# A new order of the work within the bodies of a pipelined Mamba and attention kernel

**Profile.** The page is one execution under the profiler, slowest core; times in us unless marked ns, Lnnn a source line. Parts: engine busy times, 40 slices in busy tenths (PEclk is TensorE's granted clock), DMA queues, the critical chain, the costliest instruction groups (busy, mean ns, idle before and its releaser), DMA issues. The chain is left out here.

```text
span 1798.3 us, 23830 instructions
## 1 busy us (share of the span) xinstructions
PE 1414.1 (79%) x7419; PEld 943.1 (52%) x7419; DVE 1230.9 (68%) x1496; ACT 848.5 (47%) x2062; POOL 214.2 (12%) x68
## 2 busy tenths in 40 slices
PE   3356566888988888888878888788988898888985
PEld 2012243556655555556555656466555665666664
DVE  0399898797869776987769775977688676323220
ACT  1323322544655455644565555645564455445652
POOL 0000030013010320113010300122011301120000
PEclk9868757898999999999999999999999999899996
DMA  3031334344452551544353532446263444344122
GB/s 68 22 126 57 114 91 113 91 106 128 90 105 86 131 131 43 136 103 128 68 127 96 135 95 55 129 109 143 50 141 85 122 99 77 68 90 70 37 42 46
DMA packets 242730, 168.62 MB, mean 94 GB/s; under 512 B 175280, under 2 KB 212384, under 8 KB 242592
## 3 DMA queue, kind: packets, MB, share of 16 engines
q1 hardware_dynamic: 76192, 124.97, 22.6%
q10 hardware_dynamic: 166400, 41.95, 16.9%
HBM read 120.21 MB, written 46.68 MB: 93 GB/s over the span
## 5 line engine op out<-in xcount | busy, mean ns | idle before, releaser
L1120 DVE TENSOR_REDUCE nmax<-S 128x2 f32<-128x512 f32 x256 | 175.6, 686 | 309.9 <-PE S L607 309.6
L524 PE MATMUL Y<-bx,cst 128*128 128x512 f32 x512 | 284.4, 684 | 49.4 <-DVE bx L1017 49.4
L607 PE MATMUL S<-hT,qs 128*128 128x256 f32 x1024 | 288.5, 407 | 36.0 <-DVE qs L1115 36.0
L1010 DVE TENSOR_TENSOR_SCAN bx<-dA,bx 128x1024 f32<-128x1024 f32 x128 | 303.2, 2369 | 13.2
L837 ACT ACTIVATE Pm<-S,nmax 128x256 f32<-128x256 f32 x512 | 236.7, 471 | 91.6 <-DVE nmax L1120 79.3
L744 ACT ACTIVATE dA<-dt,a_neg 128x510 f32<-128x510 f32 x256 | 169.8, 716 | 128.0 <-DVE bx L1010 86.6
L607 PEld LDWEIGHTS S<-hT,qs 128*128 128x128 f32 x1024 | 187.9, 204 | 61.6 <-DVE qs L1115 41.9
L616 PE MATMUL PT<-cst,Pm 128*128 128x128 f32 x1024 | 168.7, 290 | 56.5 <-ACT PTs L844 54.9
L844 ACT ACTIVATE PTs<-PT 128x512 f32<-128x512 f32 x256 | 154.3, 603 | 122.2 <-PE PT L616 65.8
L1169 POOL TENSOR_TENSOR bd<-mixT,cst 128x2048 f32<-128x2048 f32 x32 | 132.6, 4143 | 580.5 <-DVE mixT L1076 365.3
L524 PEld LDWEIGHTS Y<-bx,cst 128*128 128x128 f32 x512 | 109.2, 221 | 174.8 <-issue 122.4
(11 more groups left out here) (124 smaller groups left out, 1522.9 us busy)
## 6 DMA issues: line engine op xcount, KB each, us to landing
Bb<-bc_rows SPq DMA_DIRECT2D x64, 512.0 KB, 4.6
Cb<-bc_rows SPq DMA_DIRECT2D x64, 512.0 KB, 5.9
mixed_rows<-V SPq DMA_DIRECT2D x64, 256.0 KB, 2.2
v<-mixed_rows ACTq DMA_DIRECT2D x64, 256.0 KB, 6.3
attn_rows<-attn SPq DMA_DIRECT2D x64, 256.0 KB, 2.5
A2b<-attn_rows ACTq DMA_DIRECT2D x64, 256.0 KB, 6.5
proj_rows<-V SPq DMA_DIRECT2D x32, 256.0 KB, 2.1
P<-proj_rows ACTq DMA_DIRECT2D x32, 256.0 KB, 6.5
```

The source lines that it names most:

```text
L524: last = nc.tensor.matmul(Y[m][:, :], ident, bx[:, c % 3, j, :], start=(c < 2 and j == 0), stop=(c >= NCH - 2 and j == 1))
L607: last = nc.tensor.matmul(S[i % 2][:, it * L:(it + 1) * L], qs[:, i // 2 % 2, i % 2, it * P:(it + 1) * P], hT2[:, s * L:(s + 1) * L], star ...
L1010: nc.vector.tensor_tensor_scan(flat, dA[:, c % 2].rearrange("p j s t -> p (j s t)"), flat, 0.0, ALU.mult, ALU.add).then_inc(s_scan.sem, 1)
L1120: nc.vector.tensor_reduce(nmax[:, i % 2, :], S[i % 2][:, :].rearrange("p (i j) -> p i j", i=2), AX.X, ALU.max, negate=True).then_inc(s_mx. ...
```

**Starting point.**

| | before |
|---|---|
| median of 3 runs | 1792.11 us (1789.67 to 1795.54) |
| the profiled execution, its time | 1800.12 us |
| its span | 1798.3 us |
| PE busy | 1414.1 us (79%) |
| DVE busy | 1230.9 us (68%) |
| ACT busy | 848.5 us (47%) |
| POOL busy | 214.2 us (12%) |
| granted TensorE clock, mean | 0.906 |

**Task.**

```python
h = _layernorm(x) * (1 + ca) + sa
x = x + ga * mamba(h)          # conv of 4, silu, h_t = dA_t * h_(t-1) + dBx_t over 256 steps, y = C_t . h_t
h = _layernorm(x) * (1 + cb) + sb
w, sel = top_k(x @ Ws, 2)                    # per token and head, of 8 experts
v = sum over e of mix_v[e] * (x @ Wv[e])     # mix_v = sigmoid(w) on the two chosen
probs = softmax(q * scale @ k)               # 16 heads of 256 x 256 for each sequence
res = sum over h, e of mask_o[e] * (probs @ v) @ Wo[e]
x = x + gb * res
```

**Change tried.** Three things move in the plan. The scan's chunks start every 1.75 slots (rounded down to half slots) from slot 1.5, where they started every 1.625 slots (rounded down to whole slots) from slot 2.5. The ranking and what follows it is stretched: its seven steps lie in slots 8.5 to 14.5 (6.5 to 9.5 before) and the eight mixing products in slots 17.5 to 26 (13.5 to 20.5 before). The expert products (`z`) and the output projection of a pair's first sequence go from slots 23.5 to 28 of one body to slots 0.5 to 6.5 of the next. The output projection is emitted as two steps of eight matmuls. A wait for the spread mask is added ahead of the transposition of the output's mixing weights, since both sequences' masks are now nearer to each other.

```diff
+        def fills(time, *step):
+            plan(time, step, scalar=time + 0.5)
...
+        fills(7.0, "A0", "gates", 0)
+        fills(7.5, "A0", "gates", 1)
+        for j in range(4):
+            fills(8.0 + j, "A0", "values", j)
+            plan(9.0 + j, ("A0", "keep", j))
+        for d, t in enumerate((8.5, 9.5, 11.0, 12.0, 13.0, 13.5, 14.5), 1):
+            plan(t, ("A0", "rank", d))
+        plan(15.0, ("A0", "top2"), scalar=9.0)
+        plan(14.0, ("A0", "refetch"))
+        plan(15.5, ("A0", "turn"))
+        plan(16.0, ("A0", "spread", 0))
+        for rc, (t0, t1) in enumerate(((17.5, 18.5), (20.0, 21.0), (22.5, 23.5), (25.0, 26.0))):
+            fills(t0, "A0", "mix", rc, 0)
+            fills(t1, "A0", "mix", rc, 1)
...
+        plan(28.5, ("A0", "fetch", 0))
...
+        plan(19.0, ("A2a", "read", 0))
+        plan(27.0, ("A2a", "spread", 0))
+        plan(1.5, ("A2b", "attn", 1), sync=8.0)
+        for j, t in enumerate((0.5, 1.0, 2.5, 3.5)):
+            fills(t, "A2b", "z", 0, j)
+        plan(4.5, ("A2b", "read", 1))
+        plan(4.0, ("A2b", "spread", 1))
+        plan(5.5, ("A2b", "out_first", 0))
+        plan(6.5, ("A2b", "out", 0), vector=7.0, sync=7.5)
         for j in range(4):
...
-            plan(6.5 + j, ("A2b", "z", 1, j), scalar=7.0 + j)
-        plan(5.0, ("A0", "gates", 0), scalar=5.5)
-        plan(5.5, ("A0", "gates", 1), scalar=6.0)
-        plan(10.5, ("A2b", "out", 1))
-        for d in range(1, NE):
-            plan(6.0 + d / 2, ("A0", "rank", d))
-        plan(10.0, ("A0", "top2"), scalar=7.0)
...
-        for rc in range(4):
-            t = 13.5 + 2 * rc
-            plan(t, ("A0", "mix", rc, 0), scalar=t + 0.5)
-            plan(t + 1, ("A0", "mix", rc, 1), scalar=t + 1.5)
...
-        for j in range(4):
-            plan(23.5 + j, ("A2a", "z", 0, j), scalar=24.0 + j)
-            plan(21.0 + j, ("M0", "project", j), vector=21.0 + j)
-        plan(28.0, ("A2a", "out", 0), vector=28.5)
...
+            fills(8.5 + j, "A2b", "z", 1, j)
+        plan(12.0, ("A2b", "out_first", 1))
+        plan(13.0, ("A2b", "out", 1), vector=13.5, sync=14.0)
...
         for c in range(NCH):
-            t = 2.5 + (13 * c) // 8
+            t = 1.5 + (7 * c // 2) / 2
             plan(t, ("M1", "chunk", c), vector=t + 1.5)
             plan(t + 2.5, ("M1", "times_c", c))
-            plan(t + 4.5 if c < NCH - 1 else 31.0, ("M1", "sum", c))
+            plan(t + 4.0, ("M1", "sum", c))
...
-                elif name == "out":
-                    s = a[0]
-                    fill(b, s_o1, lag, s + 1)
-                    pe.wait_ge(s_zs.sem, s_zs.at(k, 4 * s + 4))
-                    for bb in range(2):
-                        for e in range(NE):
+                elif name in ("out_first", "out"):
+                    s, bb = a[0], int(name == "out")
+                    if bb == 0:
+                        fill(b, s_o1, lag, s + 1)
+                        pe.wait_ge(s_zs.sem, s_zs.at(k, 4 * s + 4))
+                    for e in range(NE):
...
+                    if bb == 1:
+                        last.then_inc(s_res.sem, 1)
...
                     dve.wait_ge(s_mo.sem, s_mo.at(k, s + 1))
+                    dve.wait_ge(s_bdo.sem, s_bdo.at(k, s))
                     nc.vector.transpose(moT[:, :, :].rearrange("p r e -> p e r"), mo[:, :, :]).then_inc(s_moT.sem, 1)
```

More of the change, by code:

```diff
@@ L254, in build @@
         plan(3.5, ("M2", "scale"))
[L255 to L264, removed]
@@ L265, in build @@
-        plan(1.0, ("A2a", "fetch", 1))
-        plan(4.5, ("M2", "transpose"), scalar=5.0)
-        plan(4.5, ("A2b", "spread", 1))
-        for j in range(4):
-            plan(6.5 + j, ("A2b", "z", 1, j), scalar=7.0 + j)
-        plan(5.0, ("A0", "gates", 0), scalar=5.5)
-        plan(5.5, ("A0", "gates", 1), scalar=6.0)
-        plan(10.5, ("A2b", "out", 1))
-        for d in range(1, NE):
-            plan(6.0 + d / 2, ("A0", "rank", d))
-        plan(10.0, ("A0", "top2"), scalar=7.0)
-        for j in range(4):
-            plan(7.0 + j, ("A0", "values", j), scalar=7.5 + j)
@@ L291, in build @@
-        plan(24.0, ("A0", "fetch", 0))
+        fills(4.5, "M2", "transpose")
+        fills(7.0, "A0", "gates", 0)
[8 more added lines that the diff above has]
+        plan(15.5, ("A0", "turn"))
@@ new lines, in build @@
+        plan(16.0, ("A0", "spread", 0))
+        for rc, (t0, t1) in enumerate(((17.5, 18.5), (20.0, 21.0), (22.5, 23.5), (25.0, 26.0))):
+            fills(t0, "A0", "mix", rc, 0)
+            fills(t1, "A0", "mix", rc, 1)
+            plan(t0 + 1.0, ("A0", "put", rc, 0))
+            plan(t1 + 1.0, ("A0", "put", rc, 1))
+            if rc < 3:
+                plan(t1 + 0.5, ("A0", "spread", rc + 1))
+        plan(28.5, ("A0", "fetch", 0))
+        plan(1.0, ("A2a", "fetch", 1))
+        for part, t in enumerate((5.0, 9.0, 14.0, 17.0)):
+            fills(t, "A2a", "face", 0, part)
+            plan(t + 1.0, ("A2a", "store", 0, part))
@@ new lines, in build @@
+        for part, t in enumerate((22.0, 26.5, 30.0)):
+            fills(t, "A2a", "face", 1, part)
+            plan(t + 1.0, ("A2a", "store", 1, part))
+        fills(0.0, "A2b", "face", 1, 3)
+        plan(1.0, ("A2b", "store", 1, 3))
+        plan(18.0, ("A2a", "attn", 0))
+        plan(19.0, ("A2a", "read", 0))
[3 more added lines that the diff above has]
+            fills(t, "A2b", "z", 0, j)
@@ L292, in build @@
+        plan(4.5, ("A2b", "read", 1))
+        plan(4.0, ("A2b", "spread", 1))
+        plan(5.5, ("A2b", "out_first", 0))
+        plan(6.5, ("A2b", "out", 0), vector=7.0, sync=7.5)
+        for j in range(4):
+            fills(8.5 + j, "A2b", "z", 1, j)
+        plan(12.0, ("A2b", "out_first", 1))
+        plan(13.0, ("A2b", "out", 1), vector=13.5, sync=14.0)
         plan(16.0, ("M0", "norm"))
         plan(17.0, ("M0", "scale"))
-        plan(18.5, ("M0", "transpose"), scalar=19.0)
-        plan(18.0, ("A2a", "attn", 0))
@@ L307, in build @@
-        plan(22.5, ("M0", "conv", 0), vector=21.5)
-        plan(23.5, ("M0", "silu", 0))
-        plan(25.0, ("M0", "conv", 1), vector=24.5)
+        fills(18.0, "M0", "transpose")
+        for j, t in enumerate((19.0, 20.5, 21.5, 23.0)):
+            plan(t, ("M0", "project", j), scalar=t + 0.5, vector=t + 0.5)
+        plan(21.0, ("M0", "conv", 0), scalar=22.5)
+        plan(23.0, ("M0", "silu", 0))
+        plan(24.0, ("M0", "conv", 1), scalar=25.0)
         plan(26.0, ("M0", "silu", 1))
-        plan(27.5, ("M0", "xdbl"))
@@ L312, in build @@
-        plan(28.5, ("M0", "dt", 0))
-        plan(29.5, ("M0", "dt", 1))
-        plan(30.5, ("M0", "log"))
+        plan(27.0, ("M0", "xdbl"), scalar=27.5, sync=28.0)
+        plan(28.5, ("M0", "dt", 0), scalar=29.0, vector=29.5)
+        plan(29.5, ("M0", "dt", 1), scalar=30.0, vector=30.5)
+        plan(31.0, ("M0", "log"))
         for c in range(NCH):
-            t = 2.5 + (13 * c) // 8
+            t = 1.5 + (7 * c // 2) / 2
             plan(t, ("M1", "chunk", c), vector=t + 1.5)
             plan(t + 2.5, ("M1", "times_c", c))
-            plan(t + 4.5 if c < NCH - 1 else 31.0, ("M1", "sum", c))
+            plan(t + 4.0, ("M1", "sum", c))
@@ L579, in step @@
                     last.then_inc(s_of.sem, 1)
-                elif name == "out":
-                    s = a[0]
-                    fill(b, s_o1, lag, s + 1)
-                    pe.wait_ge(s_zs.sem, s_zs.at(k, 4 * s + 4))
-                    for bb in range(2):
-                        for e in range(NE):
[L586 to L589, removed]
+                elif name in ("out_first", "out"):
[4 more added lines that the diff above has]
+                    for e in range(NE):
+                        last = nc.tensor.matmul(X[:, bb * P:(bb + 1) * P],
+                                                zT[:, 8 * e + 4 * bb:8 * e + 4 * bb + 4, :].rearrange("p g r -> p (g r)"),
+                                                wo_t[:, e, :], start=(e == 0), stop=(e == NE - 1))
+                    if bb == 1:
+                        last.then_inc(s_res.sem, 1)
             def project_q(k, n):
```

**After the run.** The kernel now needs 5.0% more time.

The changed kernel takes 1885.85 us (median of 4, 1879.84 to 1889.45) against 1793.82 us for the kernel before in the same comparison: ratio 1.0497, 95% interval 1.0434 to 1.0559. It is slower by 92 us.

The account below looks back on a forecast made before the run. No engine is full, so crowding bounds a body: DVE is late in some slots, PE in others. From 1792 us, 28 us saved over seven bodies and 8 us added at the end gave 1772 us, range 1738 to 1806 us.

Parts of the forecast that it names:

- The change removes almost no work and adds none that counts ... It moves work.: Whole kernel: the change only moves work; the one addition, a second wait inside the head's merge, is already met.
- 28 us that seven bodies were to save: Seven bodies between hand-overs: each was to save 4 us, 28 us in all.
- 3 us back for each body from the spread ranking: Ranking over seven slots instead of four, chunks never neighbouring: most of 4.7 us excess between row maxima returns, 3 us.
- 1 us more: End of a body takes a chunk's end, and expert products leave slots where PE is late: 1 us a body saved.
- the other side: Slots 0 to 5 crowded through one PSUM bank: 3 us a body lost, 1821 us with the tail; slower given 0.24.
- 1805 us: Same crowding in slots 0 to 5, but the ranking gives half of its part back: about 1805 us instead of 1821.
- two chunks never in neighbouring slots: Scan chunks in a body: their new spacing, with the ranking spread, was to help win back 3 us.
- DVE's empty end ... now takes a chunk's end: End of a body, where DVE waits 3.5 us for ScalarE: filling it was part of the 1 us gain.
- I add 8 us: End of the kernel: last read starts only after four expert products, 8.8 us, little hidden by a store; 8 us added.

**Why the prediction was wrong.**

**The cause of the 92 us.** The main cause is that GpSimd's mask products now start beside other DVE instructions, ones that the bodies wait for. A mask product spreads mixing weights over a mask tile of 128x2048; there are six for each pair of sequences, some 3.7 us each. After the change they meet scans, the three steps of the convolution, and `xs`, the product that ends the convolution's silu. With the products cut to 16 columns the changed kernel took 1795.19 us and the kernel before 1774.22 us, so the gap is 21 us instead of 92: some 71 us come only with the full products. In a third kernel the cut products were preceded by fills, which keep GpSimd as busy but only write. It took 1821.33 us: of the 91 us that the cut saves in the changed kernel (1885.85 - 1795.19), 65 need GpSimd's reads.

**"The change removes almost no work and adds none that counts ... It moves work."** This is the step that failed. The sum took the durations of the rows as belonging to the instructions and so put the cost of a new overlap between DVE and GpSimd at nothing. The durations belong to the instructions and what runs beside them. The scan's mean went from 2369 to 2583 ns, that of a convolution step from 752 to 1101, that of `xs` from 675 to 1714; only the product with B (`bx` from `dtx` and `Bb`, ahead of each scan) went the other way, from 1447 to 1259. In place of the 28 us that seven bodies were to save, the seven intervals between hand-overs grew by 86.6 us, and with the products cut by 21.2. The trace of the kernel before already held the warning, in the same timeline from which I took the spacing of the row maxima. First a GpSimd product, then a DVE product that takes 1.22 us in most rows:

```profile
1181.08 4.36 POOL L1169 TENSOR_TENSOR bd<-mixT,cst 128x2048 f32<-128x2048 f32 x1 [48.08 <-DVE mixT L1076]
```

```profile
1182.43 4.10 DVE L1006 TENSOR_TENSOR bx<-dtx,Bb 128x1024 f32<-128x1024 f32 x1
```

**How much was stretched and where.** The products stretch DVE by 109 us in the changed kernel and by 74 us in the kernel before (busy time with and without the cut). That is 35 us more, but the cut saves 91 us against 27. For each stretched microsecond the cut saves 0.83 us after the change and 0.36 us before it (these savings also hold what an earlier mask is worth). Place seems to count for more than amount. From the row maximum of head 22 to that of head 30 of a full body (the 32 attention heads of a body, counted from 0), where convolution, `xs` and the later mask products now meet, 59.5 us pass in the changed kernel (1142.9 - 1083.4), 48.6 us in the kernel before (1084.8 - 1036.2), and with the products cut 48.2 us in the changed kernel and 46.1 us in the kernel before. There the cut takes back nearly all of the growth.

**The forecast of 3 us back for each body from the spread ranking, and "1 us more" from DVE's empty end and the moved expert products.** With the products cut, a full body takes 204.7 us after the change and 198.1 before it, 6.6 us more where I forecast 4 less. Over all seven intervals it is 3.0 us more each. From head 2 to head 6, where the slots are that took over the expert products, it is 30.7 us for 24.1 with the full products, and 28.1 for 21.3 with the cut. This is the reason that I named for the other side (crowding in slots 0 to 5), priced there at 3 us a body; it is real, measured at 6.6 to 6.8 us, and it is the smaller part of the loss. The time of 1805 us that I gave for that case with half of the ranking's part won back doesn't follow from its terms: half of 3 us over seven bodies is 10.5 us and leads from 1821 to 1810. From head 6 to head 22, which holds the ranking and part of the mixing, the full products hide any gain (101.6 us for 100.9), and with the cut it is 100.7 us for 106.2. So 5 us or more of a body came back there once the products were out of the way, and were lost again in the other slots. Which of the moved steps brought them is not shown: besides the ranking, the gates, the values and the expert products and output of a pair's second sequence were moved, by 1 to 2.5 slots.

**What is left with the products cut, 21 us.** The new slots of the scan's chunks alone, in the kernel before with the products cut, took 1793.41 us for 1774.22, so they cost 19 us there. The prediction had them as a gain ("two chunks never in neighbouring slots"). Whether the same 19 us are the 21 us of the changed kernel is not shown, since the moved steps act on each other.

**"DVE's empty end ... now takes a chunk's end."** It does, and holds up the chain that ends the body. PE now waits 4.95 us for `rz`, the softplus input, which stands behind the last chunk on DVE; in the same body of the kernel before, its longest wait for `rz` is 0.18 us. From head 30 to head 2 of the next pair it is 26.7 us for 24.8.

```profile
1147.02 1.21 DVE L1009 TENSOR_TENSOR bx<-dtx,Bb 128x1024 f32<-128x1024 f32 x1
...
1148.34 2.29 DVE L1013 TENSOR_TENSOR_SCAN bx<-dA,bx 128x1024 f32<-128x1024 f32 x1
...
1150.55 0.73 DVE L987 TENSOR_SCALAR rz<-X,bdt 128x512 f32<-128x512 f32 x1
...
1151.33 2.07 PE L518 MATMUL X<-xdbl,w_dt 64*128 64x512 f32 x2 [4.95 <-DVE rz L987]
```

This is a matter of order and not of collisions, since the wait is as long with the products cut:

```profile
1078.85 2.07 PE L519 MATMUL X<-xdbl,w_dt 64*128 64x512 f32 x2 [4.95 <-DVE rz L988]
```

**"I add 8 us" at the end.** Right, and for the reason given: 169.0 us after the last hand-over, where it was 159.7, so 9.3 us more. After the last head's row maximum come the four expert products of the first sequence, from 1846.2 to 1856.7 us, and only then the last read; from that row maximum to the end it is 48.3 us for 41.2. The start, which the sum left out, is 6.9 us shorter.

**The clock** is in the loss, but as its carrier. PE's rows of a full body sum to 165.2 us at a granted clock of 0.96 before, 180.5 us at 0.88 after, and 171.9 us at 0.92 after with the products cut. That cut changes no instruction of PE, only the waits for DVE and GpSimd and the values in the mask, and in the kernel before the same values left the clock where it was. How much of the 92 us would stay with the clock held at one level is open, since no run holds it. I had left the clock out of the sum.

**Open.** With the two lines of the chunk schedule put back, the changed kernel takes 24 us more (1909.85 us), while the new lines alone cost the kernel before 68 us. The first of these was not run with the products cut, so its share of collisions is only read from its trace: `bx` times C is stretched to a mean of 1403 ns, from 1216 without products, but DVE as a whole is busy 5.5 us less than in the changed kernel. Of the 26 us that the fills cost, 20 lie ahead of the first hand-over, and the late mask and the busy GpSimd were not told apart. The kernel before was not run with the fills, so how the 71 us split between reads and a late mask is not known.

**What to carry to other kernels.**

Before steps are moved against each other on a shared time plan, list which instructions run beside GpSimd's long ones. A DVE instruction with two SBUF inputs that starts just after a product of 3.7 us on GpSimd paid nearly all of that here (3.44 us), and the engines behind it waited in turn; the other way round the product paid 1.7 us. Where a mean duration lies above the usual one (here 1447 ns for 1217), look for such collisions before you add up a forecast, since a new order throws the dice again: the same two lines of schedule cost 68 us with the products and 19 us without. And test such a cause with the other engine's work made small in both kernels, before and after; in one alone the cut would have looked like 91 us of cause, of which 27 were there before.

**What the runs showed of the hardware.**

- The start decides who pays: scan 5.73 us for 2.29 with the product 0.08 us ahead of it; product 5.37 us for 3.67 with the scan 0.38 us ahead.
- The scan and the three-operand form on DVE are stretched just as the product of two tiles is: a scan up to 5.79 us for 2.29, one `xs` up to 4.18 for 0.68, a product with B up to 4.71 for 1.22, all in the changed kernel. With all products cut, the 128 scans have a mean of 2292 ns, and the convolution steps 752 ns.
- A fill by GpSimd (1.80 us for 128x2048) beside the convolution leaves it at 2.33 us for three steps. This agrees with the Trainium skill, SBUF — State Buffer, section "Who interferes with whom", by which a GpSimd instruction that only writes does not contend with a DVE instruction with two SBUF inputs.
- The fills do stretch another kind: `ve`, a `tensor_scalar` of one tile and 4 columns, takes up to 1.92 us (0.17 at its shortest) and here ends with the fill at 1023.7 us, while no scan or product with B is stretched. The same section lets DVE's two-port modes contend with GpSimd, for instance of `tensor_scalar`. The stretching agrees; that `ve` blocks although it is recorded 0.09 us ahead of the fill does not show the order that the section tells. First DVE, then POOL:

```profile
1021.76 1.92 DVE L939 TENSOR_SCALAR ve<-mv 128x4 f32<-128x4 f32 x1
```

```profile
1021.85 1.80 POOL L1167 MEMSET bd<- 128x2048 f32 x1
```

- A cut of GpSimd's work alone raised the granted TensorE clock of the changed kernel from 0.874 to 0.913 over the span (0.901 to 0.913 in its runs, against 0.874 to 0.879). In the kernel before, where the cut frees less, it stayed at 0.902 to 0.916.
